# Earlier loads, a longer opening of each batch and a third score bank in a two-layer attention and expert kernel

**Profiler page.** The page is one execution under the profiler, slowest core; times in us unless marked ns, Lnnn a source line. Parts: engine busy times, 40 slices in busy tenths (PEclk is TensorE's granted clock), DMA queues, the critical chain, the costliest instruction groups (busy, mean ns, idle before and its releaser), DMA issues. The chain is left out here.

```text
span 1271.6 us, 21703 instructions
## 1 busy us (share of the span) xinstructions
PE 1094.5 (86%) x6440; PEld 758.3 (60%) x6440; DVE 698.2 (55%) x2496; ACT 626.2 (49%) x1797; POOL 413.7 (33%) x600
## 2 busy tenths in 40 slices
PE   3669899898399992888968999999995899999994
PEld 2559788796266560333436778777774566656652
DVE  5898978674224545799745547455553123332333
ACT  6235545555244331777966676676773332222221
POOL 3275545543200232434208344344443100000132
PEclk9989999999599995698979999999998899999998
DMA  9980000004281218000000000000014524040013
GB/s 316 286 224 2 1 18 1 18 12 204 67 309 52 100 67 315 4 1 2 1 1 1 1 2 19 2 6 13 2 43 190 169 127 197 2 199 1 17 46 133
DMA packets 38640, 100.77 MB, mean 79 GB/s; under 512 B 3008, under 2 KB 31488, under 8 KB 35840
## 3 DMA queue, kind: packets, MB, share of 16 engines
q1 hardware_dynamic: 34784, 89.13, 20.1%
q0 software_dynamic: 3744, 10.24, 2.3%
HBM read 67.03 MB, written 32.33 MB: 78 GB/s over the span
## 5 line engine op out<-in xcount | busy, mean ns | idle before, releaser
L1245 PE MATMUL bank<-ring,e_xsT 128*128 x552 | 264.1, 601 | 0.7 <-ACT e_xsT L1286 0.4
L587 ACT ACTIVATE a_p<-a_p,a_nmax 128x128 f32<-128x128 f32 (+1 forms) x384 | 170.1, 444 | 167.1 <-DVE a_nmax L955 166.7
L736 POOL TENSOR_TENSOR a_p<-a_p,a_rinv 128x256 f32<-128x256 f32 x192 | 154.7, 827 | 234.4 <-DVE a_rinv L963 234.0
L1319 DVE TENSOR_TENSOR e_hid<-e_up,bank 128x256 f32<-128x256 f32 x138 | 58.0, 420 | 239.4 <-ACT e_up L1293 181.1
L1293 ACT ACTIVATE e_up<-bank 128x256 f32<-128x256 f32 x138 | 52.9, 383 | 268.4 <-PE bank L1245 268.2
L1219 POOL DMA_INDIRECT ys<-rows,e_home x46 | 44.2, 960 | 362.7 <-issue 208.9
L1245 PEld LDWEIGHTS bank<-ring,e_xsT 128*128 128x128 f32 x552 | 105.3, 193 | 77.2 <-issue 70.5
L955 DVE CUSTOM_DVE_ANT_0 a_p<-bank,con 128x128 f32<-128x128 f32 (+1 forms) x384 | 115.7, 352 | 49.0 <-issue 48.5
L1264 PE MATMUL bank<-ring,e_hidT 128*128 x552 | 141.8, 380 | 0.0
L426 PE MATMUL bank<-a_yb,whi_qkv 128*128 128x256 f32 x640 | 135.6, 308 | 6.8 <-DVE a_yb L915 4.2
L426 PEld LDWEIGHTS bank<-a_yb,whi_qkv 128*128 128x128 f32 x640 | 103.8, 196 | 31.2 <-issue 23.3
(11 more groups left out here) (209 smaller groups left out, 1934.7 us busy)
## 6 DMA issues: line engine op xcount, KB each, us to landing
ring<-wm SPq DMA_DIRECT2D x6, 6144.0 KB, 17.9
xs<-g_zero SPq DMA_DIRECT2D x2, 9252.0 KB, 63.9
wraw<-wa SPq DMA_DIRECT2D x10, 1024.0 KB, 13.3
rows<-xs SPq DMA_DIRECT2D x46, 128.5 KB, 2.0
k_rep<-ctx_rep SPq DMA_DIRECT2D x4, 1024.0 KB, 5.9
keys<-k_part SPq DMA_DIRECT2D x4, 512.0 KB, 2.6
x_keys<-keys SPq DMA_DIRECT2D x4, 512.0 KB, 5.7
x_planes<-ys SPq DMA_DIRECT2D x8, 256.0 KB, 7.7
```

The lines of the kernel that those rows point to most:

```text
L587: nc.scalar.activation(p, p, ACT.Exp, scale=-1.0, bias=nmax[u % 3][:, k:k + 1], accum_out=total[u % 3][:, k:k + 1]).then_inc(expd, 1)
L736: nc.gpsimd.tensor_tensor(p, p, r[:, :, k:k + 1].to_broadcast([P, 2, n]), ALU.mult).then_inc(p_ok, 1)
L1245: mm = nc.tensor.matmul(psH[s % 2][:], xsT[:, t, k, :], ring[:, bass.ds(w, 2 * CF)], start=(k == 0), stop=(k == KB - 1))
```

**Old kernel.**

| what | value |
|---|---|
| median of 3 runs | 1271.79 us (1271.34 to 1273.53) |
| the profiled execution, its own time | 1273.4 us |
| span of the profiled execution | 1271.6 us |
| PE / DVE / ACT / POOL busy | 86% / 55% / 49% / 33% |
| maxima, DVE L1539, x128 | 81.6 us busy, 17.7 us idle before, 15.7 of it until PE L1684 |
| exponents, ACT L1625, x128 | 70.8 us busy, 18.0 us idle before |
| planes, x_planes<-ys, 8 loads of 256 KB | 7.7 us from issue to landing |
| rows, rows<-xs, 46 loads of 128.5 KB | 2.0 us from issue to landing |

**Reference program.**

```python
def reference(x, ctx_512, ...):            # x: (4, 256, 256), ctx: (4, 256, 64)
    x = x + graph(ctx_512, layernorm(x))    # learned top-k graph blended with adjacency
    x = x + ffn0(layernorm(x))              # causal attention + 8 experts, top 2, SiLU, hidden 512
    x = x + cross(layernorm(x), ctx_512, ctx_512)
    x = x + ffn1(layernorm(x))              # causal attention + 8 experts, top 2, ReLU, hidden 1024
    return x

def cross(q, k, v):                         # 32 query heads, 8 key heads, head width 8
    qh = q.reshape(B, S, 8, 4, 8).transpose(0, 2, 3, 1, 4)
    kh = k.reshape(B, S, 8, 8).transpose(0, 2, 1, 3)
    vh = v.reshape(B, S, 8, 8).transpose(0, 2, 1, 3)
    weights = softmax(einsum('bkgsd,bktd->bkgst', qh, kh) / sqrt(8))
    return einsum('bkgst,bktd->bkgsd', weights, vh).transpose(0, 3, 1, 2, 4).reshape(B, S, 256)
```

**Change tried.** SyncE reads the addresses of the first two row slots and issues their loads at the end of the attention block; the clearing block is gone, and GpSimd clears the same semaphores inside the expert block. The loads of batch 0's two planes and keys are issued at the end of layer 0's expert block. In the cross attention the opening begins a step later and takes five steps, with the two planes combined in separate steps; for batches 1 to 3 GpSimd does the three splitting operations that VectorE did; the raw scores rotate through three banks instead of two; the identity is cast by ScalarE, and the blanks of batch 0 are set ahead of those of the others.

```diff
@@ -127,6 +127,25 @@
...
+def load_rows(sp, g, lay, first, end):
+    at = [sp.value_load(g["src"][0:1, t:t + 1], min_val=0, max_val=(NXS - 1) * P) for t in range(first, min(end, first + 2))]
+    if first == 0:
+        sp.wait_ge(g["sent"][lay.n], NB * 2 * TS * 16)
+    for t in range(first, end):
+        r = at[t - first] if t < first + 2 else sp.value_load(g["src"][0:1, t:t + 1], min_val=0, max_val=(NXS - 1) * P)
+        sp.dma_start(g["rows"][:, t, :], g["xs_dram"][lay.n][bass.ds(r, P), :]).then_inc(g["row_in"][t], 16)
+def load_planes(sp, g, b):
+    for k in range(2):
+        row = k * NB * S + b * S
+        sp.dma_start(g["planes"][k][:, b * TS:(b + 1) * TS, :],
+                     g["ys_dram"][0][row:row + S, :].rearrange("(t p) d -> p t d", p=P)).then_inc(g["got"][k][b], 16)
+    sp.dma_start(g["keys"][:, b], g["keys_dram"][b]).then_inc(g["keys_in"][b], 16)
...
@@ -346,6 +365,8 @@
...
                 sp.wait_ge(g["filled"][1], 16)
+            sp.wait_ge(tail, WEIGHTS)
+            load_rows(sp, g, lay, 0, 2)
...
@@ -1178,11 +1199,7 @@
...
         def _(sp):
-            first = [sp.value_load(g["src"][0:1, t:t + 1], min_val=0, max_val=(NXS - 1) * P) for t in range(2)]
-            sp.wait_ge(g["sent"][lay.n], NB * 2 * TS * 16)
-            for t in range(NSLOT):
-                r = first[t] if t < 2 else sp.value_load(g["src"][0:1, t:t + 1], min_val=0, max_val=(NXS - 1) * P)
-                sp.dma_start(acc[:, t, :], g["xs_dram"][lay.n][bass.ds(r, P), :]).then_inc(row_in[t], 16)
+            load_rows(sp, g, lay, 2, NSLOT)
             if lay.n == 0:
...
@@ -1195,9 +1212,10 @@
...
                             fetch_keys(sp, b + 2)
+            sp.wait_ge(back, 16 * NSLOT)
             if lay.n == 0:
+                load_planes(sp, g, 0)
                 return
-            sp.wait_ge(back, 16 * NSLOT)
             for q in range(NT // 2):
...
@@ -1213,6 +1231,8 @@
...
                 nc.gpsimd.tensor_tensor(x[:, both, :], x[:, both, :], y[:, both, :], ALU.add).then_inc(summed, 1)
+            for spent in g["spent"]:
+                pool.sem_clear(spent)
             pool.wait_ge(home_ok, 2)
...
@@ -1363,7 +1383,7 @@
...
     pT = [scratch(f"x_pT{i}", [P, TS, 2, 2 * S]) for i in range(4)]
-    keys = scratch("x_keys", [P, NB * XKV * S // 2]).bitcast(BF16).rearrange("p (b h t) -> p b h t", b=NB, h=XKV)
+    keys, keys_in, planes = g["keys"], g["keys_in"], g["planes"]
     high = scratch("x_high", [P, NT * D // 2]).bitcast(BF16).rearrange("p (t d) -> p t d", t=NT)
...
@@ -1376,10 +1396,8 @@
...
     scale = scratch("x_scale", [P, 3, NT])
-    planes = [g["planes"][:, k * NT * D:(k + 1) * NT * D].rearrange("p (t d) -> p t d", t=NT) for k in range(2)]
     loaded = sem("x_loaded")
-    keys_in = [sem(f"x_keys_in{b}") for b in range(NB)]
     got = g["got"]
...
@@ -1403,7 +1421,7 @@
...
     fin = sem("x_fin")
-    psS, psP, psT, psO, psU = bank[0:2], bank[2:4], bank[4], bank[5], bank[6]
+    psS, psP, psT, psO, psU = [bank[0], bank[1], bank[7]], bank[2:4], bank[4], bank[5], bank[6]
     psT = psT[:].bitcast(BF16)
...
@@ -1425,14 +1443,8 @@
...
             sp.dma_start(tok, g["ctx_tok_in"]).then_inc(loaded, 16)
-            for b in range(NB):
-                sp.dma_start(keys[:, b], g["keys_dram"][b]).then_inc(keys_in[b], 16)
-            sp.wait_ge(g["back"][0], 16 * NSLOT)
-            for b in range(NB):
-                for k in range(2):
-                    row = k * NB * S + b * S
-                    sp.dma_start(planes[k][:, tiles_of(b), :],
-                                 g["ys_dram"][0][row:row + S, :].rearrange("(t p) d -> p t d", p=P)).then_inc(got[k][b], 16)
+            for b in range(1, NB):
+                load_planes(sp, g, b)
             load_pieces(sp, g, 1)
...
@@ -1442,6 +1454,19 @@
...
+            def split_queries(b, i):
+                xb, tiles = xn[:, tiles_of(b), :], tiles_of(b)
+                pool.wait_ge(split, 4 * b + 1 + i)
+                if i == 0:
+                    nc.gpsimd.tensor_tensor(xb, xb, high[:, tiles], ALU.subtract).then_inc(split, 1)
+                elif i == 1:
+                    nc.gpsimd.tensor_copy(mid[:, tiles], xb).then_inc(split, 1)
+                else:
+                    nc.gpsimd.tensor_tensor(xq[:, tiles, :, 5 * XD:6 * XD].rearrange("p t h c -> p (t h) c"),
+                                            xb.rearrange("p t (h c) -> p (t h) c", c=XD),
+                                            mid[:, tiles].rearrange("p t (h c) -> p (t h) c", c=XD),
+                                            ALU.subtract).then_inc(split, 1)
...
@@ -1465,25 +1490,30 @@
...
-            nc.gpsimd.memset(xq[:, :, :, 6 * XD:XR].rearrange("p t h c -> p (t h) c"), 0.0).then_inc(blank, 1)
+            nc.gpsimd.memset(xq[:, tiles_of(0), :, 6 * XD:XR].rearrange("p t h c -> p (t h) c"), 0.0).then_inc(blank, 1)
             nc.gpsimd.memset(vals, 0.0).then_inc(blank, 1)
...
             power(0)
+            nc.gpsimd.memset(xq[:, TS:NT, :, 6 * XD:XR].rearrange("p t h c -> p (t h) c"), 0.0).then_inc(blank, 1)
             for k in STEPS:
...
                     split_maxima(*at)
-                if opening(k, 1):
-                    power(opening(k, 1))
-                for i in range(2):
-                    if opening(k, 2 + i):
-                        spread_queries(opening(k, 2 + i), i)
+                if opening(k, 3):
+                    power(opening(k, 3))
+                if opening(k, 4):
+                    spread_queries(opening(k, 4), 0)
+                    split_queries(opening(k, 4), 0)
+                if opening(k, 5):
+                    split_queries(opening(k, 5), 1)
+                    spread_queries(opening(k, 5), 1)
+                    split_queries(opening(k, 5), 2)
...
         def _(dve):
-            def combine(b):
-                for k in range(2):
+            def combine(b, first, end):
+                for k in range(first, end):
                     dve.wait_ge(got[k][b], 16)
...
@@ -1516,18 +1546,17 @@
...
-            def split_queries(b):
-                xb = xn[:, tiles_of(b), :]
-                if b == 0:
-                    dve.wait_ge(normed, TS)
-                dve.wait_ge(split, 4 * b + 1)
-                nc.vector.tensor_tensor(xb, xb, high[:, tiles_of(b)], ALU.subtract).then_inc(split, 1)
-                dve.wait_ge(split, 4 * b + 2)
-                nc.vector.tensor_copy(mid[:, tiles_of(b)], xb).then_inc(split, 1)
-                dve.wait_ge(split, 4 * b + 3)
-                nc.vector.tensor_tensor(xq[:, tiles_of(b), :, 5 * XD:6 * XD].rearrange("p t h c -> p (t h) c"),
+            def split_first():
+                xb, tiles = xn[:, 0:TS, :], tiles_of(0)
+                dve.wait_ge(normed, TS)
+                dve.wait_ge(split, 1)
+                nc.vector.tensor_tensor(xb, xb, high[:, tiles], ALU.subtract).then_inc(split, 1)
+                dve.wait_ge(split, 2)
+                nc.vector.tensor_copy(mid[:, tiles], xb).then_inc(split, 1)
+                dve.wait_ge(split, 3)
+                nc.vector.tensor_tensor(xq[:, tiles, :, 5 * XD:6 * XD].rearrange("p t h c -> p (t h) c"),
                                         xb.rearrange("p t (h c) -> p (t h) c", c=XD),
-                                        mid[:, tiles_of(b)].rearrange("p t (h c) -> p (t h) c", c=XD),
+                                        mid[:, tiles].rearrange("p t (h c) -> p (t h) c", c=XD),
                                         ALU.subtract).then_inc(split, 1)
...
@@ -1537,7 +1566,7 @@
...
                     nc.vector.tensor_reduce(nmax[u % 2][:, t].rearrange("p (h e) -> p h e", e=2)[:, :, e],
-                                            psS[e][:].rearrange("p (h s) -> p h s", h=2),
+                                            psS[(4 * n + q) % 3][:].rearrange("p (h s) -> p h s", h=2),
                                             AX_X, ALU.max, negate=True).then_inc(m_ok, 1)
...
@@ -1564,28 +1593,26 @@
...
-            nc.vector.tensor_copy(ident, con[:, C_ID:C_ID + P]).then_inc(ident_ok, 1)
-            combine(0)
+            combine(0, 0, 2)
             row_moments(0)
...
             normalize(0)
-            split_queries(0)
+            split_first()
             dve.wait_ge(loaded, 16)
...
                     maxima(*at)
-                if opening(k, 0):
-                    combine(opening(k, 0))
-                if opening(k, 1):
-                    row_moments(opening(k, 1))
-                if opening(k, 2):
-                    row_scales(opening(k, 2))
-                    normalize(opening(k, 2))
-                    split_high(opening(k, 2))
+                for i in range(2):
+                    if opening(k, 1 + i):
+                        combine(opening(k, 1 + i), i, i + 1)
                 if opening(k, 3):
-                    split_queries(opening(k, 3))
+                    row_moments(opening(k, 3))
+                if opening(k, 4):
+                    row_scales(opening(k, 4))
```

(46 more changed lines are left out.)

**Forecast.** Barriers and row loads bound the expert entries, planes queued behind keys the cross-attention entry, VectorE's opening work its steps: 1271.8 - 5.7 - 4.5 - 8 = 1253.6 us. Predicted 1253.5 us, range 1244 to 1264.

**Effect.** Change in run time: -1.7%.

The changed kernel takes 1250.67 us (median of 4 runs, 1250.50 to 1251.89) against 1272.66 us before in the same rounds (1271.34 to 1274.24): ratio 0.9829, 95% interval 0.9812 to 0.9846. The profiled spans are 1248.7 and 1271.6 us.

What follows compares the result with a forecast made beforehand.

Steps and rivals of the forecast that it cites:

- the three stretches it priced: Expert-block entries, cross-attention entry and the steps inside the cross attention: 5.7, 4.5 and 8 us off 1271.8.
- Entry of the expert blocks: Start of both layers' expert blocks: dropping the clearing block and loading first rows early saves 5.7 us together.
- The separate block for clearing semaphores: First expert block's entry: GpSimd idles 7.41 us against 2.76 in layer two; moving the clears saves about 4.7 us.
- The early loads: Both expert entries: hide part of 3.6 us before the first transpose, but SyncE reaches the barrier later; 0.5 us per layer.
- Entry of the cross attention: VectorE waits 5.96 us for batch 0's planes behind two megabytes of keys; loading during the barrier saves 4.5 us.
- The expected collision with GpSimd's memsets: Cross-attention entry: the combine may meet GpSimd's memsets; allowed for in the 4.5 us, without its own size.
- Steps of the cross attention: Inside the cross attention: less VectorE work, spread opening, TensorE one bank ahead; 8 us saved, ordinary steps hardly shorter.
- the excess of each full opening: Cross-attention steps: some 5 us extra in each full opening, three fifths expected back, less in the first.
- the pair that the forecast took as ordinary: Cross attention, 529.95 to 537.26 before the change: two steps of 3.65 us each, taken as ordinary.
- the strongest way to the other side: Cross-attention openings: GpSimd falls behind, holding transposes some 7 us in each of three; early loads delay barriers; 1276 us, slower 0.03.

**Why the prediction was right, and which of its steps were not.**

The time, 1250.67 us, lies in the range of 1244 to 1264 us around the forecast of 1253.5. The main cause of the gain is that three stretches in which engines stood waiting were cut by about 6 us each: the entry of the first expert block (5.84 us less), the entry of the cross attention (6.38 us less), and the steps of the cross attention (6.60 us less). Those three are 18.8 of the 22.9 us between the profiled spans; 4.0 more lie in attention code that was not changed and whose time moved by up to 2.7 and 4.5 us among otherwise like kernels. The two largest single causes are the third score bank (5.75 us) and the place of the first planes ahead of the keys in the queue (5.45 us). That the total came so close is in part luck: the forecast gain was 18.2 us, the three stretches it priced gave 19.4 (6.4, 6.4 and 6.6 against 5.7, 4.5 and 8, the second layer's entry counted with the first), the misses in them went both ways, and the 4.0 us of unchanged code came on top.

**Entry of the expert blocks, forecast 5.7 us for both.** Measured are 5.84 us at the first and 2.26 at the second, of which the second block gave 1.71 back. The sum is near; its two terms were mis-sized against each other. The separate block for clearing semaphores was priced at 4.7 us from the second layer's idle time (7.41 - 2.76). With that block alone put back, the gap from the last scatter to the first transposes grew from 5.21 to 7.69 us, 2.5. The error was to take the second layer's barrier as the price without the block: without block and without early loads GpSimd still idled 4.64 us there. The early loads were priced at 0.5 us, because SyncE would hold the barrier back. With the early loads alone undone the gap grew to 8.26 us, so they bring 3.05: of the 3.6 us for address reads and flight behind the barrier 0.8 were left, and the barrier ended no later for them (GpSimd idled 4.41 us with them).

**Entry of the cross attention, forecast 4.5 us, measured 6.38.** The wait for the planes behind the keys was the right wait. But the forecast had the planes "fly during the barrier" as the gain. With the planes issued behind the barrier, yet ahead of the other keys, the first combine came 6.76 us after the last scatter, against 4.30 with the change and 12.21 before: the place in the queue is worth 5.45 us and the barrier 2.46. SyncE did hold the barrier back, as forecast, by 0.6 us (GpSimd idled 3.30 us, and 2.68 with the planes issued behind it). The expected collision with GpSimd's memsets came, in another operation: the combine took its usual 1.67 us beside one memset (0.53 us), and the normalization behind it was held for 2.85 us instead of 0.73 by the next (2.65 us).

**Steps of the cross attention, forecast 8 us, measured 6.60, and here the reason was wrong in the main.** The forecast put VectorE's opening work between the maxima and TensorE, and expected three fifths of the excess of each full opening back, less in the first batch, from taking work off VectorE, spreading the rest, and letting TensorE run one bank ahead; the bank was named last and had no term of its own. That TensorE waits for maxima was right. With two banks and everything else of the change kept, the steps took 132.36 us against 133.21 before: the relief of VectorE and the spreading were worth a net 0.85 us, all of it in the first batch, and nothing in the full openings. The third bank took the steps from 132.36 to 126.61 us. Its effect lies where TensorE waits for a maximum before it can write the next scores (65.9 us of idle matmuls and weight loads before, 59.6 with two banks, 36.4 with three): between TensorE and VectorE one more product can now wait, so a step in which VectorE does something else first is partly absorbed.

The gain also lay elsewhere than forecast: 3.56 us in the first batch, and 0.99 and 1.79 in the two full openings, where some 3 each were expected. That ordinary steps would stay was right (6.88 us for two, in both), but the pair that the forecast took as ordinary had 7.31 us, so the excess of a full opening was 5.9 us and not 5.

**Why the relief was worth so little: the strongest way to the other side came true in part.** The forecast's rival saw GpSimd falling behind with splitting and spreading in two steps. In the changed kernel the two long steps of a full opening took 6.56 and 5.33 us where 6.88 for two is ordinary. GpSimd's copy (1.46 us) and the new subtraction (1.15) stand back to back, and VectorE's two additions of SBUF tensors end only with them: 2.31 us, against 1.34 before, where the copy stood alone, and 0.36 beside neither. TensorE then idles 2.91 us, and the granted clock of the two steps falls to 0.71, a mean of the levels of 1.2 and 2.4 GHz; in the second step TensorE is busy throughout, at 0.54. With only the order changed, the addition ahead of the opening's work, it took 0.36 us again, TensorE idled 0.95 us, and the step took 4.18. With the splitting back on VectorE the addition took 1.34 us and TensorE idled 1.94: its idle time is 0.6 us longer than the addition in all three.

A second cost is hidden behind the first: with the addition moved ahead, the next step still took 5.58 us, as TensorE then waited 1.89 us for GpSimd's last subtraction before the next batch's transposes, which is the forecast's rival in small. With the splitting back on VectorE, all steps together took 123.02 us, 3.59 less than with the change and 10.19 less than before: that move alone lost time, and the change without it has the shortest steps of all that were run.

The Trainium skill, page "SBUF — State Buffer", section "Who interferes with whom", states that a VectorE instruction with two SBUF inputs contends with a GpSimd instruction that reads SBUF, that VectorE's tensor_scalar in a 2-port mode contends with GpSimd, and that the later one blocks fully. For the two inputs the traces agree: the addition of two SBUF tensors was held (2.31 us), the multiplication just ahead of it, with one input from PSUM, was not (0.29 us beside the same copy). The normalization, a tensor_scalar, was held by a memset; in which mode it ran, no row shows. The page also says that an instruction with two SBUF inputs does not contend with one that only writes; the combine's 1.67 us beside a memset agrees.

What stays open: why the barrier at the first expert block takes longer than at the second; what the third bank brings by itself in the kernel before; what the longer opening is worth without the splitting on GpSimd and with two banks; and which part of the 4 us in the attention stretches, if any, is the change's.

**What to carry to other kernels.**

Before pricing a wait at a phase's beginning, look at what stands ahead of it in the same queue: putting two small loads ahead of larger ones was worth twice what the overlap with the barrier was (5.45 against 2.46 us). In a loop in which two engines hand a buffer to and fro, one more buffer can be worth more than taking work off the engine that is waited for (5.75 against a net 0.85 us). Work moved to GpSimd is not free for VectorE (moving 1.8 us of it per opening cost 3.59 us in the steps): count which VectorE operations of two SBUF inputs fall beside it, and what engine waits behind them.

**What the runs showed that was not expected.**

The granted clock of identical attention code differs from execution to execution (0.91 and 1.00 in the stretch from 40 to 60 us of the two profiled runs), and the two attention phases differ by up to 2.7 and 4.5 us among like kernels. That is as much as most single parts of this change, so parts were judged by their own stretch of the trace and not by the total alone. And an earlier start was partly given back: in the second expert block the transposes began 2.26 us sooner, yet the second row slot was waited for (0.71 us), its four matmuls ran partly at the lower clock (2.63 us instead of 1.88), and the block took 1.71 us longer.
